# Self attention of the first token tile moved into the adapter loop of the last batches

### What is the reference?

```
x = x + L0_xattn(layernorm(x), mask, ctx, Wq, Wk, Wv, Wo, gate)   # adapter attention, "a_"
x = x + L0_attn(layernorm(x), Wq, bq, Wk, bk, Wv, bv, Wo, bo)      # self attention, "b_"
x = x + L0_ffn(layernorm(x), w1, g1, w2, g2, w3, g3)               # ternary weights, "c_"
x = x + L1_xattn(...); x = x + L1_attn(...); x = x + L1_ffn(...)   # "d_", "e_", "f_" (experts)

# L0_xattn: 32 heads of 8; 32 own keys (rope, mask) and 257 context keys
w = softmax(q k^T / sqrt(8) + mask);  a = tanh(gate) * softmax(q ak^T / sqrt(8))
out = (w v + a av) @ Wo
# L0_attn: 4 groups of 64 features, each batch attends to its own 32 tokens
q, k, v = x @ Wq + bq, x @ Wk + bk, x @ Wv + bv
out = softmax(q k^T / 2) v @ Wo + bo
```

### What was edited?

Tile 0's projection, residual and norm move into the loop's step 6; the self attention's bias product into step 5; tile 0's transposed input, queries and keys into step 7, its values, scores and softmax into the loop's tail. What TensorE makes of these inside the loop lies in the last 128 columns of the four score banks. The norm is done for one tile at a time. The copy `a_ot` ahead of the projection is removed. The load of weight group 6 stands behind tile 0's exponentials. The tiles of the self attention lie in the place of the last experts' weights, and some semaphores are shared. Cut to the core:

```diff
+    def tails(bank, banks):
+        return ps[:, bank:bank + banks, TAIL:512]            # TAIL = 512 - P
+    def norm_one(dve, n, t):
+        layer_wait(dve, n, t + 1)
+        dve.bn_aggr(mv_all[:, t, :], st_all[:, t, :]).then_inc(aggr_ready.sem, 1)
+        dve.wait_ge(aggr_ready.sem, aggr_ready.at(n, t + 1))
+        dve.tensor_scalar(std_all[:, t:t + 1], mv_all[:, t, 1:2], EPS_LN, None, ALU.add).then_inc(var_ready.sem, 1)
...
 # adapter_attention, pool
                 copies(b + 1, 1 - j)
+                if b == BT + 2:
+                    norm_one_pool(eng, n + 1, 0)
...
             shares(B - 2, 0)
+            b_part["bias_added"](eng, 0)
             shares(B - 1, 1)
 # adapter_attention, scalar
+            def tail_out(act, u):
+                if u == 0:
+                    b_part["input_out"](act, 0)
+                elif u >= 2:
+                    b_part["queries_keys_out"](act, 0, u - 2)
...
                     g = 2 * u + k
+                    if b == B - 1 and k == 1:
+                        tail_out(act, u)
                     ins = act.activation(pr[j][:, g, :], ps[:, S_BANK[u % 2] + k, S:LK], ACT.Exp,
...
-                if b in A_LOADS:
+                if b in A_LOADS and b < B - 1:
                     load_group(act, A_LOADS[b])
...
-            for t in range(NT - 1):
-                stage(t)
+            b_part["values_out"](act, 0)
             shares_turned(B - 1)
             scales_turned(B - 1, 1, False)
-            stage(NT - 1)
+            b_part["exps"](act, 0)
+            load_group(act, A_LOADS[B - 1])
 # adapter_attention, vector
+                if b == BT + 1 and u == 0:
+                    b_part["bias_out"](dve)
+                if b == BT + 2 and u == 0:
+                    add(0)
                 dve.tensor_reduce(nm[j][:, 2 * u:2 * u + 2], ps[:, s0:s0 + 2, S:LK], AX.X, ALU.max,
...
                 if at > 1:
                     combine(b - 2, j)
+                if b == BT + 2:
+                    norm_one(dve, n + 1, 0)
                 if at > 0:
                     sums(b - 1, 1 - j)
                     turn_out(b - 1, 2, at < 2)
                     turn_out(b - 1, 3, at < 2)
+                if b == BT + 2:
+                    b_part["normal"](dve, 0)
+                if b == B:
+                    b_part["softmax_in"](dve, 0)
...
-            for t in range(NT - 1):
-                add(t)
             combine(B - 1, 1)
+            b_part["softmax_out"](dve, 0)
             add(NT - 1)
 # adapter_attention, tensor
                 for g in range(m * HA, m * HA + HA):
+                    if b == BT + 1 and g == 0:
+                        b_part["bias"](pe)
+                    if b == BT + 2 and g == 0:
+                        project(0)
+                    if b == B - 1 and g == 0:
+                        b_part["turn"](pe, 0)
+                    if b == B - 1 and g >= HA and g % 2 == 0:
+                        b_part["queries_keys"](pe, 0, (g - HA) // 2)
                     ins = pe.matmul(ps[:, g % HA, 0:LK], lhsT=qbd[j][rows(g), m, :, :]...
...
-                pe.wait_ge(ot_ready.sem, ot_ready.at(t, 1))
+                pe.wait_ge(o_out.sem, o_out.at(t * BT + BT, 0))
+                if t == 0:                                     # two halves, into the score banks' tails
+                    for k in range(KT):
+                        for m in range(KT):
+                            ins = pe.matmul(ps[:, k, TAIL:512], lhsT=oT_all[:, m, tile_cols(t)],
+                                            rhs=wo[:, m, k * P:k * P + P], start=(m == 0), stop=(m == KT - 1))
...
                     turn(b - 1, 1 - j, 2, at < 2)
+                    if b == B:
+                        b_part["values"](pe, 0)
+                        b_part["scores"](pe, 0)
                     weigh(b - 1, 1 - j, 0)
                     turn(b - 1, 1 - j, 3, at < 2)
-                if b == B:
-                    for t in range(NT - 1):
-                        project(t)
 # self_attention: its steps as functions with the work of before; their new order
+        scalar:  shares_out(0) input_out(1) outputs_out(0) queries_keys_out(1, 0) queries_keys_out(1, 1)
+                 load_group(7) values_out(1) sum_group(6) exps(1) sum_group(7) shares_out(1) outputs_out(1)
+        vector:  norm_one(1) normal(1) round_group(4) add(0) round_group(5) softmax_in(1) limit_group(6)
+                 softmax_out(1) round_group(6) limit_group(7) add(1)
+        tensor:  turn_shares(0) turn(1) weigh(0) queries_keys(1, 0) queries_keys(1, 1) project(0) values(1)
+                 scores(1) mean_group(6) turn_shares(1) weigh(1) mean_group(7) project(1)
```

More of the change, by code:

```diff
@@ L149, in norm_vector, with norm_one_pool @@
         dve.wait_ge(aggr_ready.sem, aggr_ready.at(n + 1, 0))
-        dve.tensor_scalar(std_all[:, :], mv_all[:, :, 1], EPS_LN, None, ALU.add).then_inc(var_ready.sem, 1)
-        dve.wait_ge(rstd_ready.sem, rstd_ready.at(n, 1))
+        dve.tensor_scalar(std_all[:, :], mv_all[:, :, 1], EPS_LN, None, ALU.add).then_inc(var_ready.sem, NT)
+        dve.wait_ge(rstd_ready.sem, rstd_ready.at(n, NT))
     def norm_pool(pool, n):
         pool.wait_ge(neg_half_ready.sem, neg_half_ready.at(0, 1))
-        pool.wait_ge(var_ready.sem, var_ready.at(n, 1))
-        pool.tensor_tensor(rstd_all[:, :], std_all[:, :], neg_half[:, :], ALU.pow).then_inc(rstd_ready.sem, 1)
+        pool.wait_ge(var_ready.sem, var_ready.at(n, NT))
+        pool.tensor_tensor(rstd_all[:, :], std_all[:, :], neg_half[:, :], ALU.pow).then_inc(rstd_ready.sem, NT)
+    def norm_one(dve, n, t):
[3 more added lines that the diff above has]
+        dve.tensor_scalar(std_all[:, t:t + 1], mv_all[:, t, 1:2], EPS_LN, None, ALU.add).then_inc(var_ready.sem, 1)
+    def norm_one_pool(pool, n, t):
+        pool.wait_ge(var_ready.sem, var_ready.at(n, t + 1))
+        pool.tensor_tensor(rstd_all[:, t:t + 1], std_all[:, t:t + 1], neg_half[:, t:t + 1], ALU.pow)\
+            .then_inc(rstd_ready.sem, 1)
     def normed(dve, dst, t):
@@ L164, in build, with add_to_x @@
     x_link = chain("x_link", 1)
-    def add_to_x(dve, n, t, y):
+    def add_to_x(dve, n, t, y, halves=False):
+        x = x_all[:, t, :].rearrange("p (k c) -> p k c", k=KT) if halves else x_all[:, t, :]
         x_link.at(n * NT + t)
-        x_link.link(dve, dve.tensor_tensor(x_all[:, t, :], y, x_all[:, t, :], ALU.add))
+        x_link.link(dve, dve.tensor_tensor(x, y, x, ALU.add))
         finish_tile(dve, n + 1, t)
@@ L182, in build @@
     phases = []
+    b_part = {}
     def phase(make):
@@ L707, in step, with add @@
                     round_half(dve, A_ROUNDS[b], 1)
+            def add(t):
+                dve.wait_ge(y_psum.sem, y_psum.at(t, 1))
+                if t == 0:
+                    add_to_x(dve, n, t, tails(0, 2), halves=True)
+                else:
+                    add_to_x(dve, n, t, ps[:, 0, 0:HID])
             for b in range(3):
@@ L880, in project @@
             def project(t):
-                pe.wait_ge(ot_ready.sem, ot_ready.at(t, 1))
-                for m in range(KT):
-                    ins = pe.matmul(ps[:, Y_BANK[t], 0:HID], lhsT=ot[:, t, m, :], rhs=wo[:, m, :], start=(m == 0),
-                                    stop=(m == KT - 1))
+                pe.wait_ge(o_out.sem, o_out.at(t * BT + BT, 0))
+                if t == 0:
+                    for k in range(KT):
+                        for m in range(KT):
+                            ins = pe.matmul(ps[:, k, TAIL:512], lhsT=oT_all[:, m, tile_cols(t)],
+                                            rhs=wo[:, m, k * P:k * P + P], start=(m == 0), stop=(m == KT - 1))
+                else:
+                    for m in range(KT):
+                        ins = pe.matmul(ps[:, 0, 0:HID], lhsT=oT_all[:, m, tile_cols(t)], rhs=wo[:, m, :],
+                                        start=(m == 0), stop=(m == KT - 1))
                 ins.then_inc(y_psum.sem, 1)
@@ L978, in self_attention @@
         wqk, wv, wo, bqk, bvT, bo, same = b_wqk, b_wv, b_wo, b_bqk, b_bvT, b_bo, b_same
[L979 to L989, removed]
+        home = Shelf(F_AT + (NW - 6) * 2 * WE)
+        yb = home.put("b_yb", [P, HID])
+        xn = home.put("b_xn", [P, HID])
+        xnT = home.put("b_xnT", [P, KT, P])
+        qk = home.put("b_qk", [P, 2 * KT, P])
+        v = home.put("b_v", [P, HID])
+        sc = home.put("b_sc", [P, NH, P])
+        mx = home.put("b_mx", [P, NH])
+        sm = home.put("b_sm", [P, NH])
+        ri = home.put("b_ri", [P, NH])
+        pT = home.put("b_pT", [P, NH, P])
+        oT = home.put("b_oT", [P, KT, P])
+        assert home.top <= F_AT + NW * 2 * WE
         w_loaded = b_w_loaded
@@ new lines, in self_attention, with head @@
+        pT_psum, pT_ready, o_psum, o_ready, y_psum = (shared("pT_psum", 1, NT), shared("pT_ready", 1, NT),
+                                                      shared("o_psum", 1, NT), signal("b_o_ready"),
```

(208 more changed lines are left out.)

136 lines of the change are left out of this document (29 added, 107 removed).

### What does the profiler show before the change?

How to read it: one execution, slowest core, us unless ns; L and a number is a source line. 1 busy time by engine, 2 the same in 40 slices (tenths; PEclk the granted TensorE clock), 3 DMA queues, 4 the chain that set the end, 5 groups by cost and what they waited for, 6 DMA issues and landing times.

```text
span 391.8 us, 6206 instructions; the slowest of 8 cores (386.8 to 391.8 us)
## 1 busy us (share of the span) xinstructions
PE 289.8 (74%) x2040; PEld 208.1 (53%) x2045; DVE 281.4 (72%) x715; ACT 209.9 (54%) x523; POOL 113.8 (29%) x142
## 2 busy tenths in 40 slices
PE   1778999787967576876585688779768786748744
PEld 0676767566645454734373466567546664224323
DVE  1336688999794778779466999596406998496983
ACT  2117767477841144366123555796862752387982
POOL 1100272862711010111233444311103850532110
PEclk9989999999995597589567969699898969887998
DMA  7995111443002599320230144440000000000000
GB/s 177 253 239 176 32 29 31 139 139 110 8 21 88 173 330 282 111 104 6 55 99 0 29 134 134 136 132 6 0 2 0 12 15 6 0 1 2 1 13 13
DMA packets 21282, 31.73 MB, mean 81 GB/s; under 512 B 13506, under 2 KB 14980, under 8 KB 19204
## 3 DMA queue, kind: packets, MB, share of 16 engines
q1 hardware_dynamic: 19524, 18.77, 18.1%
q10 hardware_dynamic: 1728, 12.58, 9.3%
HBM read 30.52 MB, written 0.26 MB: 79 GB/s over the span
## 4 chain that ended last, share of the span: by engine, by line
DVE 38%; PE 32%; issue 11%; ACT 9%; DMA 6%; POOL 2%; ACTq 1%; SPq 0%; DVEq 0%; POOLq 0%
DMA g_ring<-in_g_w 4%; DVE f_wt L304 3%; PE ps L758 3%; PE ps L777 3%; DVE a_nm L632 2%; DVE d_qs L1819 2%; DVE f_ams L2761 2%; PE ps L808 2%; DMA a_wqk<-in_a_wqk 2%; PE ps L1993 2%; PE ps L861 2%; PE ps L827 2%; PE ps L2850 2%; ACT g_abs L251 2%; DVE d_st L1853 2%
## 5 line engine op out<-in xcount | busy, mean ns | idle before, releaser
L522 ACT ACTIVATE a_pr<-ps,a_nm 128x257 f32<-128x257 f32 x64 | 29.8, 477 | 14.9 <-DVE a_nm L632 14.9
L251 ACT ACTIVATE g_abs<-g_ring 128x1024 bf16<-128x1024 f32 x30 | 31.3, 1049 | 4.3 <-DVE c_wt L304 3.5
L304 DVE SCALAR_TENSOR_TENSOR f_wt<-g_ring,f_ws,g_neg 128x1024 bf16<-128x1024 f32 x24 | 31.0, 1312 | 0.3
L1755 ACT ACTIVATE d_pr<-d_st,d_nm 128x257 f32<-128x257 f32 x32 | 16.0, 501 | 25.8 <-DVE d_nm L1857 25.8
L1971 PE MATMUL ps<-d_kc,d_qc 128*128 128x257 f32 x64 | 22.4, 482 | 4.5 <-POOL d_qc L1674 3.2
L157 POOL TENSOR_TENSOR rstd_all<-std_all,neg_half 128x2 f32<-128x2 f32 x6 | 4.3, 718 | 71.5 <-DVE std_all L150 71.5
L2850 PE MATMUL ps<-f_wt,f_nxT 128*128 128x512 bf16 x61 | 18.4, 435 | 6.9 <-DVE f_act L2740 4.9
L640 DVE COPY a_pT<-ps 128x512 f32<-128x512 f32 x32 | 21.1, 684 | 2.6 <-PE ps L827 2.6
L632 DVE TENSOR_REDUCE a_nm<-ps 128x2 f32<-128x514 f32 x32 | 21.8, 683 | 0.0
L827 PE MATMUL ps<-ident,a_pr 128*128 128x128 f32 x128 | 19.8, 278 | 0.5 <-DVE a_pT L640 0.5
L287 POOL TENSOR_SCALAR g_neg<-g_ring,c_ws 128x2048 bf16<-128x2048 f32 x3 | 16.3, 5442 | 9.4 <-DVE c_wt L304 9.4
(11 more groups left out here) (358 smaller groups left out, 830.9 us busy)
## 6 DMA issues: line engine op xcount, KB each, us to landing
g_ring<-in_g_w ACTq DMA_DIRECT2D x12, 1024.0 KB, 5.5
g_ring<-in_g_w SPq DMA_DIRECT2D x3, 1024.0 KB, 4.8
a_cT<-in_ctx SPq DMA_DIRECT2D x8, 257.0 KB, 4.2
d_cT<-in_ctx SPq DMA_DIRECT2D x8, 257.0 KB, 3.9
d_wo<-in_d_wo SPq DMA_DIRECT2D x1, 2048.0 KB, 13.2
a_wqk<-in_a_wqk SPq DMA_DIRECT2D x2, 512.0 KB, 7.6
d_wuq<-in_d_wuq SPq DMA_DIRECT2D x1, 768.0 KB, 5.7
b_wqk<-in_b_wqk SPq DMA_DIRECT2D x1, 512.0 KB
```

The costliest lines, as they stand in the source:

```text
L251: act.activation(g_abs[:, k, :], g_ring[:, g % SLOTS, k, :], ACT.Abs, accum_out=g_asum[:, 2 * g + k:2 * g + k + 1]).then_inc(g_abs_sum.sem, 1)
L304: ins = dve.scalar_tensor_tensor(to, w, limit, g_neg[:, k, :], ALU.is_gt, ALU.subtract)
L522: ins = act.activation(pr[j][:, g, :], ps[:, S_BANK[u % 2] + k, S:LK], ACT.Exp, bias=nm[j][:, g:g + 1], accum_out=ssum[j][:, 0, g:g + 1])
L1755: ins = act.activation(pr[j][:, g, :], st[u][:, k, :], ACT.Exp, bias=nm[u][:, k:k + 1], accum_out=sm[j][:, g:g + 1])
```

### How fast was the old version?

| what | before |
|---|---|
| time, median of 3 runs | 395.27 us (394.81 to 397.13) |
| the profiled execution: its time | 393.86 us |
| span of its slowest core (of all cores) | 391.8 us (386.8 to 391.8) |
| busy in the span: TensorE, VectorE, ScalarE, GpSimd | 74%, 72%, 54%, 29% |
| 95.0 to 116.0 us (about the last two full rounds of the loop): TensorE, VectorE, ScalarE busy | 16.54, 18.63, 14.64 us |
| 116.0 to 126.0 us (the loop's tail): the same | 6.65, 5.57, 1.53 us; granted clock 0.62 |
| 136.0 to 150.0 us (in self attention): the same | 9.73, 10.64, 7.25 us; granted clock 1.00; DMA 299 GB/s |

### What was expected?

The prediction took the adapter loop, then one weight transfer, to bound the kernel where the change acts. Loop cost 3 us, less 0.5 (rounding), 0.4 (copy) and 1 (clock), gave about +1 us: 396.0 us, range 390.5 to 400.5.

### Did it help?

The kernel now needs 1.1% more time.

The changed kernel takes 400.28 us (median of 4 runs, lowest 398.50) where the kernel before takes 395.04 us. The ratio is 1.0114, with a 95% interval of 1.0061 to 1.0167: slower by 2.4 to 6.6 us. In a later timing beside more runs of the kernel before it is 1.0150 (1.0099 to 1.0200). The ratios leave out executions in which one die was disturbed.

A forecast was written before the change was run, and what follows sets the result against it.

The forecast's parts named there:

- within 1%: Whole kernel: forecast 396.0 us, no change; chance 0.62, against 0.18 for faster and 0.20 for slower by over 1%.
- The freed time would turn into waiting for the load of weight group 7: Self attention behind the adapter: the stretch keeps its length, as the load still waits for the same rounding.
- 0.5 us would come back from an earlier rounding: Self attention behind the adapter: perhaps 0.5 us returns because the rounding comes earlier.
- Of 5 us of work put into the loop, 2 would hide and 3 land on the path: Adapter loop: about 5 us added on three engines, perhaps 2 us hidden, 3 us on the path.
- The room: Last round of the adapter loop: VectorE busy 10.33 of 10.50 us, TensorE only 7.94, so perhaps 2 us hide.
- The removed copy and a faster clock: The removed copy gives back 0.42 us; a busier TensorE perhaps 1 us of the low clock in the tail.
- The sum: Whole kernel: 3 - 0.5 - 0.4 - 1, about +1 us.
- The strongest way to a slower end: Loop hides none of 5 us plus some 2 us of handovers, nothing returns: 402 us; slower by over 1%: 0.20.
- The rival on the fast side: Self attention: load lands early enough for the shortened arithmetic to count, about 388 us; faster by over 1%: 0.18.

### Why was the prediction right about the load and too low on the cost?

The main cause of the slower time: the change pays for tile 0's work inside the adapter loop, 3.95 us in three steps, and the time that this frees behind the loop is hidden by one weight load and the sums that stand behind it. It was predicted at 396.0 us with "within 1%" as the likeliest; it came to 400.28 us, at a ratio of 1.0114 to the kernel before (1.0061 to 1.0167), and of 1.0150 in a second timing. A step below is the time from VectorE's reduction of one batch's self scores to that of the next, the adapter's end is the issue of the first load of the later layer, and the loop's tail lies between batch 7's reduction and that end. Stretches are means over the 8 cores of a trace.

**The freed time would turn into waiting for the load of weight group 7.** Right, and shown. The load is issued on ScalarE's queue when the rounding that frees its slot has ended, and lands 14.01 us later on the slowest core; the sums of its absolute values, 2.19 us, stand ahead of the copy of tile 1's shares. In the changed kernel the shares were ready 6 us before ScalarE could copy them. With only the sums moved behind that copy, the ratio to the kernel before fell from 1.0114 to 1.0021, and tile 1's last statistics came 22.40 us after the adapter's end instead of 28.15. The same move in the kernel before changed nothing measurable (0.9985, 0.9946 to 1.0024), since its arithmetic ended together with the load and the sums. That tie is where the prediction said too much: it held that the arithmetic did not end this part of the kernel before, but on six of the eight cores the arithmetic came last there, by 0.3 to 0.8 us. So the change shortened one of two equally long chains.

**0.5 us would come back from an earlier rounding.** The rounding did come earlier, but little came back from it. The load was issued 5.99 us after the adapter's end instead of 7.05, and ScalarE began its sums 20.62 us after it instead of 20.91, a gain of 0.3 us. From the adapter's end to the next block's first product the time shortened by 1.15 us (29.35 to 28.20); of this another 0.5 us came because the copy no longer waited for the shares, and 0.3 behind the copy. Why the load lands so late: the changed kernel's page of the profile gives 5.8 us from issue to landing as the median of the twelve 1 MB loads of this ring on ScalarE's queue; this one took 14.0, while the later layer's loads ran from SyncE's queue and the DMA share was 1.00. The Trainium skill (DMA: Bandwidth & Descriptors, Issuing engines are not separate DMA queues) says that transfers issued by different engines run on the same 16 DMA engines and interleave; this case's trace agrees, by those two durations. That the load would land early if the others waited was not tried.

**Of 5 us of work put into the loop, 2 would hide and 3 land on the path.** This step failed: 3.95 us landed. On TensorE alone the work was 5.7 us, near the estimate: its busy time grew by 2.47 us in the step of batch 5 (10.47 to 12.94), by 0.77 in that of batch 6 and by 2.45 in that of batch 7 (9.11 to 11.56). The steps grew by 1.51, 0.42 and 2.02 us. The room was read from a window of 105.5 to 116.0 us, in which VectorE is busy 10.33 and TensorE 7.94 of 10.50 us. That window is no step: it begins in the middle of one and reaches into the loop's tail. Cut from mark to mark, the last step of the kernel before is 10.12 us long on the slowest core, TensorE is busy 9.11 of it and VectorE 8.54; it was TensorE that had next to no room. This is how the step reads in the kernel before and in the changed kernel (length, then busy time of TensorE, its weight loads, VectorE, ScalarE, GpSimd, clock, DMA):

```profile
101.34:111.46 10.12, 9.11 (x92) 6.61 (x90) 8.54 (x25) 7.55 (x26) 6.14 (x5) 1.00 0.03 5
104.35:116.40 12.05, 11.56 (x107) 8.62 (x106) 8.72 (x25) 8.76 (x30) 7.15 (x6) 1.00 0.03 4
```

In the changed kernel TensorE is busy 96% of the step, and VectorE idles 3.3 us of it where it idled 1.6. The timeline of the step shows the order that makes it so (in brackets the idle time before, and what ended it):

```profile
112.10 1.06 PE L1094 MATMUL ps<-b_xnT,b_wqk 128*128 128x128 f32 x8
...
113.08 0.76 PE L854 MATMUL ps<-a_kT,a_qbd 32*128 32x289 f32 x4
...
113.77 1.16 PE L1094 MATMUL ps<-b_xnT,b_wqk 128*128 128x128 f32 x8
113.89 0.23 DVE L655 SCALAR_TENSOR_TENSOR a_sf<-ps,a_amask 128x64 f32<-128x64 f32 x1 [0.65 <-PE ps L854]
...
114.86 0.76 PE L854 MATMUL ps<-a_kT,a_qbd 32*128 32x289 f32 x4
...
115.66 0.23 DVE L655 SCALAR_TENSOR_TENSOR a_sf<-ps,a_amask 128x64 f32<-128x64 f32 x1 [0.95 <-PE ps L854]
```

Queries and keys (L1094) stand ahead of each pair of score products (L854) on TensorE's queue, and VectorE (L655) waits for the scores. With the bias product taken out of the loop again its step was back at 12.02 us, as in the kernel before, though the step after it grew by 0.36; with the transposed input, queries and keys taken out theirs was back at 9.97: each paid for its place.

**The removed copy and a faster clock would give 1.4 us in the loop's tail.** The tail gave 0.92 and 0.63 us in the two traces of the changed kernel. Two traces of the tail of before, one of them with the sums moved behind it, differ by 0.94 us, so how much of it is the change is not settled. The faster clock is not shown: the granted clock of the tail is 0.80 and 0.89 in those two traces, and 0.87 and 0.83 in the two of the changed kernel.

**The sum.** Predicted: 3 - 0.5 - 0.4 - 1, about +1 us. By the first pair of traces: 3.95 - 0.92 - 1.15, +1.9 us as a mean of the cores. By the ratios: +4.5 (2.4 to 6.6) and +5.9 us. What lies between the traced +1.9 and the ratios stays open. It is not in the steps, whose means repeat to 0.05 us, and in the traces the start and the part after self attention scatter alike in both kernels. Over the executions that the ratios count, the mean span of the cores is 4.3 and 3.5 us longer than before in the two timings; the two traced executions were the shortest of their timings (398.50 and 396.94 us). The metric takes the slowest core: on the slowest cores of the first pair of traces, 391.8 and 396.4 us, the steps, the tail and self attention together account for 0.8 us, the start for 1.1 and the part after self attention for 2.7, and these two scatter by 4 to 7 us from core to core. The mean granted clock of the executions is lower, 0.866 and 0.863 against 0.873, and the traces show where: from the adapter's end to the next block's first product it is 0.73 in the kernel before and 0.67 and 0.64 in the changed one, whose TensorE is busy 11.0 and 12.4 us there instead of 19.6; after that it is 0.84 in all three. So the lower clock lies in a stretch that got shorter, and the traces show no time lost to it elsewhere.

**The strongest way to a slower end**, everything in the loop with nothing given back at 402 us, came nearest in its time: most of the added work did land on the path, and little was given back. But of the 5 us above the kernel before, the traced stretches hold only 1.9, so that the measured time came near 402, and still stayed inside the range given (390.5 to 400.5) by 0.2 us, is luck as much as this mechanism. The rival on the fast side, the load landing early enough at 388 us, did not occur: the sums began 0.3 us earlier.

### What carries over to other kernels?

Before work is moved out of a stretch, look for what would end that stretch if its arithmetic were shorter: here a load with its sums ended within 0.8 us of the arithmetic, and freeing 6 us gained 1. Before work is moved into a loop, cut the trace from the mark of one step to the same mark of the next, and take the room from there, engine by engine; a window that is not a step averages two limits. And a wait that nothing in its stage needs, such as a sum for a later block, belongs behind the stage's own chain: in the changed kernel that one move of order was worth 3.15 us.

### What did the runs show that was not expected?

Behind the load of group 7 stood the next one. With the sums moved behind tile 1's outputs, the next block's first product waited 2.65 us (mean over the cores) for the last of the later layer's loads, which the program issues only when the adapter has ended. An earlier issue hardly meant an earlier landing: the load of group 7 was issued 1.06 us earlier, and its sums began 0.3 us earlier. And the steps of the loop repeat between cores and runs to 0.2 us, most of them to a few hundredths, while the start, the tail and the last stretch scatter by 1 us and more; an effect of 1 us is read from the steps, not from the span.
